# Sampling stage of a two-part convolution kernel: samples written in place into three rotating fields, inner tiles paired in a bank

## The diff under test

`S` and `sampled`, two buffers each, become one tensor `fields` with three slots, one of eight rows and two of five rows; band g uses slot g modulo 3. The samples of a tile are written over the columns of the sampling matrix they were made from, in row order (rows of 56 columns) and no longer tile after tile. In a five-row band two inner tiles put their samples into one bank, one beside the other, and one eviction of 450 columns takes both: six pieces instead of ten, at taps 0, 1, 3, 4, 6 and 7 of the step (in the last step at taps 0 to 5). Eight-row bands keep twelve pieces. The convolution reads rows of `fields`, so its result is in row order and leaves its bank in one eviction (one for each half in the last band) instead of one for each run of tiles of equal width. The second image takes its bands in the order 1, 2, 0, 3 to 7, 9, 8, so that eight-row bands fall on the eight-row slot; the first takes them 0 to 9. A wait of VectorE on the samples of band g - 2 is dropped.

```diff
...
@@ -46,7 +45,8 @@
 SRC = WIN * WIN
 START = [0] + [EDGE + TSTEP * i for i in range(TILES - 2)] + [HW - EDGE]
 SIZE = [EDGE] + [TSTEP] * (TILES - 2) + [EDGE]
-ORDER = list(range(TILES - 2)) + [TILES - 1, TILES - 2]
+ORDERS = (list(range(TILES)), [1, 2, 0, *range(3, TILES - 2), TILES - 1, TILES - 2])
+FIELDS = 3
 AXES = 2
 OFFCH = AXES * TAPS
 REP = 32
@@ -78,29 +78,40 @@
 def pieces(size):
+    if size * 2 * TSTEP * TAPS <= 512:
+        inner = [range(j, j + 2) for j in range(1, TILES - 1, 2)]
+    else:
+        inner = [range(j, j + 1) for j in range(1, TILES - 1)]
     out = []
-    for j in range(TILES):
-        n = size * SIZE[j]
-        if n * TAPS <= 512:
-            out.append((j, 0, TAPS))
+    for tiles in [range(0, 1), *inner, range(TILES - 1, TILES)]:
+        if size * TAPS * sum(SIZE[j] for j in tiles) <= 512:
+            out.append((tiles, 0, TAPS))
         else:
-            out += [(j, 0, 5), (j, 5, TAPS - 5)]
+            out += [(tiles, 0, 5), (tiles, 5, TAPS - 5)]
     return out
 def last_piece(band, tile):
-    return max(k for k, piece in enumerate(pieces(SIZE[band])) if piece[0] == tile)
+    return max(k for k, piece in enumerate(pieces(SIZE[band])) if tile in piece[0])
+def pieces_at(band, t, last):
+    n = len(pieces(SIZE[band]))
+    if n > TAPS:
+        return [t] if t < TAPS else list(range(TAPS, n))
+    at = tuple(range(n)) if last else SAMPLES_AT
+    return [at.index(t)] if t in at else []
+SAMPLES_AT = (0, 1, 3, 4, 6, 7)
 BANDS = IMAGES * TILES
 def band_of(g):
-    return ORDER[g % TILES]
+    return ORDERS[g // TILES][g % TILES]
@@ -119,19 +130,19 @@
 WINDOWS_AT = (0, 3, 6)
-def new_chunks():
+def new_chunks(order):
     need, seen = [], set()
     for s in range(TILES):
-        rows = range(START[ORDER[s]], START[ORDER[s]] + SIZE[ORDER[s]])
+        rows = range(START[order[s]], START[order[s]] + SIZE[order[s]])
         chunks = set(range(CHUNKS)) if s == 2 else {r // ROWS for r in rows}
         need.append(sorted(chunks - seen))
         seen |= chunks
     return need
-NEW_CHUNKS = new_chunks()
+NEW_CHUNKS = [new_chunks(order) for order in ORDERS]
 def ring_uses():
@@ -146,13 +157,13 @@
     for s in range(1, BANDS + 1):
         per = 1 if s < BANDS else 2
         for t in range(TAPS):
-            uses[s][t].append(("sample", s - 1, t))
+            uses[s][t] += [("sample", s - 1, k) for k in pieces_at(band_of(s - 1), t, s == BANDS)]
             if s >= 2 and t * per < TAPS:
                 share(s, t, s - 2, 0, range(t * per, min(TAPS, (t + 1) * per)))
             if s == BANDS and t in LAST_AT:
                 k = LAST_AT.index(t)
                 share(s, t, s - 1, 0, range(k * LAST_TAPS, (k + 1) * LAST_TAPS))
-        uses[s][TAPS] += [("sample", s - 1, k) for k in range(TAPS, len(pieces(SIZE[band_of(s - 1)])))]
+        uses[s][TAPS] += [("sample", s - 1, k) for k in pieces_at(band_of(s - 1), TAPS, s == BANDS)]
     share(BANDS, TAPS, BANDS - 1, 1, range(TAPS))
     return uses, work
@@ -491,8 +502,7 @@
             vp_0 = sb("vp_0", [C, PADW, PADW], scope=early)
             h_0 = sb("h_0", [C, PIX], F32R, scope=early)
             xp_0 = sb("xp_0", [C, PADW, PADW], scope=early)
-        S = sb("S", [C, s_edge + s_mid])
-        sampled = sb("sampled", [C, s_edge + s_mid])
+        fields = sb("fields", [C, s_edge + (FIELDS - 1) * s_mid])
         R_0 = sb("R_0", [OFFK, PIX], BF16)
         gT = sb("gT", [SRC, TILES, C])
         win = sb("win", [C, 2, WIN_TILES * SRC])
...
@@ -660,12 +672,15 @@
             return PAIR_FIRST.index(p) if p in PAIR_FIRST else p - 3
+        def field_of(g):
+            slot, size = g % FIELDS, SIZE[band_of(g)]
+            assert size == TSTEP or slot == 0
+            at = s_edge + (slot - 1) * s_mid if slot else 0
+            return fields[:, at:at + TAPS * size * HW].rearrange("p (t r w) -> p t r w", t=TAPS, w=HW)
         def s_of(g):
-            b = band_of(g)
-            at = 0 if g % 2 == 0 else s_edge
-            assert SIZE[b] == TSTEP or at == 0
-            return S[0:SRC, at:at + TAPS * SIZE[b] * HW].rearrange("p (t r w) -> p t r w", t=TAPS, w=HW)
+            return field_of(g)[0:SRC]
         def s_tap(q):
             return s_of(q // TAPS)[:, q % TAPS].rearrange("p r w -> p (r w)")
@@ -673,14 +688,12 @@
         def group(k):
             return range(WIN_TILES * k, min(WIN_TILES * (k + 1), TILES))
-        def samples_of(i):
-            b, at = band_of(i), (i % 2) * s_edge
-            return sampled[:, at:at + TAPS * SIZE[b] * HW].rearrange("p (t q) -> p t q", t=TAPS)
+        def across(tiles):
+            return slice(START[tiles[0]], START[tiles[-1]] + SIZE[tiles[-1]])
         def part_of(i, p):
-            rows = SIZE[band_of(i)]
             tiles = PARTS[i][p]
-            return rows * START[tiles[0]], rows * sum(SIZE[j] for j in tiles), rows
+            return across(tiles), SIZE[band_of(i)] * sum(SIZE[j] for j in tiles)
         def columns(g):
             return SIZE[band_of(g)] * HW
...
@@ -971,29 +984,26 @@
             def read_sample(i, k):
                 b = band_of(i)
-                j, t0, nt = pieces(SIZE[b])[k]
-                n = SIZE[b] * SIZE[j]
+                tiles, t0, nt = pieces(SIZE[b])[k]
+                n = SIZE[b] * sum(SIZE[j] for j in tiles)
                 act.wait_ge(slot_mm.sem, SLOT["sample", i, k] + 1)
-                src = bank[BANKS["sample", i, k][0][0]][:, 0:nt * n].rearrange("p (t q) -> p t q", t=nt)
-                at = SIZE[b] * START[j]
-                nc.scalar.activation(samples_of(i)[:, t0:t0 + nt, at:at + n], src, ACT.Copy,
-                                     scale=1.0 if i < ACT_CUTS else -1.0).then_inc(slot_read.sem, 1)
+                src = bank[BANKS["sample", i, k][0][0]][:, 0:nt * n]
+                to = field_of(i)[:, t0:t0 + nt, :, across(tiles)]
+                if len(tiles) == 1:
+                    to = to.rearrange("p t r w -> p (t r) w")
+                    src = src.rearrange("p (q w) -> p q w", w=SIZE[tiles[0]])
+                else:
+                    to = to.rearrange("p t r (j w) -> p j (t r) w", j=len(tiles))
+                    src = src.rearrange("p (j q w) -> p j q w", j=len(tiles), w=SIZE[tiles[0]])
+                nc.scalar.activation(to, src, ACT.Copy, scale=1.0 if i < ACT_CUTS else -1.0).then_inc(slot_read.sem, 1)
             def read_conv(i, p):
                 b = band_of(i)
-                _, n, rows = part_of(i, p)
-                got = bank[BANKS["conv", i, p][0][0]][:, 0:n]
-                to = rows3(d_of[i // TILES])[:, START[b]:START[b] + rows, :]
+                cols, n = part_of(i, p)
                 act.wait_ge(slot_mm.sem, SLOT["conv", i, p] + 1)
-                at = 0
-                for width, run in groupby(PARTS[i][p], key=lambda j: SIZE[j]):
-                    tiles = list(run)
-                    x, m = START[tiles[0]], rows * width * len(tiles)
-                    last = nc.scalar.activation(
-                        to[:, :, x:x + width * len(tiles)].rearrange("p r (j w) -> p j r w", w=width),
-                        got[:, at:at + m].rearrange("p (j r w) -> p j r w", r=rows, w=width), ACT.Copy)
-                    at += m
-                last.then_inc(slot_read.sem, 1)
+                nc.scalar.activation(rows3(d_of[i // TILES])[:, START[b]:START[b] + SIZE[b], cols],
+                                     bank[BANKS["conv", i, p][0][0]][:, 0:n].rearrange("p (r w) -> p r w", r=SIZE[b]),
+                                     ACT.Copy).then_inc(slot_read.sem, 1)
             def distances(q):
                 act.wait_ge(bc_mm.sem, q + 1)
@@ -1367,9 +1377,6 @@
             def step(g, t):
                 q = g * TAPS + t
                 if g < BANDS and t < TAPS:
-                    if t == 0 and g >= 2:
-                        dve.wait_ge(slot_mm.sem, SLOT["sample", g - 2, last_piece(band_of(g - 2), TILES - 1)] + 1)
                     product(q)
                 if ACT_CUTS <= g < BANDS and t:
                     cut(q - 1)
@@ -1592,22 +1599,25 @@
             def samples(i, k):
                 b = band_of(i)
-                j, t0, nt = pieces(SIZE[b])[k]
+                tiles, t0, nt = pieces(SIZE[b])[k]
                 bank_free("sample", i, k)
-                pe.wait_ge(win_read.sem, WIN_GROUPS * i + j // WIN_TILES + 1)
-                mm(bank[BANKS["sample", i, k][0][0]][:, 0:nt * SIZE[b] * SIZE[j]], gT[:, j, :],
-                   s_of(i)[:, t0:t0 + nt, :, START[j]:START[j] + SIZE[j]], start=True, stop=True).then_inc(slot_mm.sem, 1)
+                pe.wait_ge(win_read.sem, WIN_GROUPS * i + tiles[-1] // WIN_TILES + 1)
+                n = nt * SIZE[b] * SIZE[tiles[0]]
+                for u, j in enumerate(tiles):
+                    last = mm(bank[BANKS["sample", i, k][0][0]][:, u * n:(u + 1) * n], gT[:, j, :],
+                              s_of(i)[:, t0:t0 + nt, :, across((j,))], start=True, stop=True)
```

(18 more changed lines are left out.)

## The program it belongs to

```python
x = x + L0_conv_ref(_gn(x), ...)          # dynamic-weight convolution block
x = x + L1_conv_ref(_gn(x), ...)          # deformable convolution block

offset = conv3x3(x, offset_w) + offset_b  # dy, dx of each of 9 taps
y0, x0 = floor(py), floor(px); ty, tx = py - y0, px - x0
samp = corner(y0, x0, (1-ty)*(1-tx)) + corner(y0, x0+1, (1-ty)*tx) \
     + corner(y0+1, x0, ty*(1-tx)) + corner(y0+1, x0+1, ty*tx)
out = einsum('bkhwc,ock->bohw', samp, weight)
out = relu(group_norm(out) * gn_gamma + gn_beta)
```

## The kernel as it stood

| | us |
|---|---|
| median of 3 runs (lowest 589.76) | 589.97 |
| the profiled execution, span of its slowest core | 588.3 |
| spans of its eight cores | 583.8 to 588.3 |
| busy there: TensorE, VectorE, ScalarE, GpSimd | 487.2, 362.2, 347.4, 190.9 |
| of the stretch 480 to 520 us (40 us): TensorE, VectorE, ScalarE, GpSimd | 38.32, 26.63, 37.49, 14.88 |

### One profiled run, no edit

The page is one execution under the profiler, slowest core; times in us unless marked ns, Lnnn a source line. Parts: engine busy times, 40 slices in busy tenths (PEclk is TensorE's granted clock), DMA queues, the critical chain, the costliest instruction groups (busy, mean ns, idle before and its releaser), DMA issues.

```text
span 588.3 us, 7803 instructions; the slowest of 8 cores (583.8 to 588.3 us)
## 1 busy us (share of the span) xinstructions
PE 487.2 (83%) x2454; PEld 306.5 (52%) x2454; DVE 362.2 (62%) x815; ACT 347.4 (59%) x805; POOL 190.9 (32%) x404
## 2 busy tenths in 40 slices
PE   0498617899961799788999887999999999999990
PEld 0343202455541434466777665554567667876760
DVE  3403205599999768875776897352665666666504
ACT  1274400243333101798899896675898899999823
POOL 1000000177676226565543362130321344221000
PEclk9999957999995799789999999999999999999995
DMA  8766540421000000000000000000000002000002
GB/s 184 200 151 142 142 106 0 110 60 42 22 0 0 3 1 14 10 1 2 1 0 2 2 1 3 1 10 5 10 1 0 2 2 109 2 1 1 1 0 114
DMA packets 10405, 21.44 MB, mean 36 GB/s; under 512 B 3189, under 2 KB 5257, under 8 KB 10232
## 3 DMA queue, kind: packets, MB, share of 16 engines
q1 hardware_dynamic: 10360, 20.89, 13.8%
HBM read 5.27 MB, written 3.21 MB: 14 GB/s over the span
## 4 chain that ended last, share of the span: by engine, by line
PE 47%; DVE 15%; ACT 15%; SPq 9%; issue 8%; DMA 3%; POOL 1%; ACTq 0%; POOLq 0%; DVEq 0%
PE pair L1599 9%; PE pair L1610 8%; SPq L757 8%; PE pair L1638 6%; PE pair L1583 6%; ACT pair L1001 5%; PE pair L1566 4%; PE pair L1567 3%; ACT S L1005 3%; ACT sampled L979 3%; PE pair L1621 3%; PE pair L1530 3%; DMA stage<-xp 2%; DVE S L1338 2%; DVE S L1348 2%
## 5 line engine op out<-in xcount | busy, mean ns | idle before, releaser
L1001 ACT ACTIVATE pair<-pair 121x560 f32<-121x560 f32 (+1 forms) x180 | 124.0, 689 | 35.5 <-PE pair L1638 35.2
L1599 PE MATMUL pair<-S,gT 121*128 121x225 f32 (+3 forms) x416 | 131.3, 399 | 1.2 <-DVE S L1348 0.5
L1338 DVE SCALAR_TENSOR_TENSOR S<-pair,S 121x280 f32<-121x280 f32 (+1 forms) x180 | 86.7, 481 | 73.5 <-ACT S L1005 72.4
L1610 PE MATMUL pair<-sampled,def_w 128*128 128x280 f32 (+2 forms) x378 | 123.8, 416 | 0.7 <-ACT sampled L979 0.7
L979 ACT ACTIVATE sampled<-pair 128x225 f32<-128x225 f32 (+2 forms) x208 | 83.8, 404 | 14.7 <-PE pair L1599 13.6
L1229 DVE SCALAR_TENSOR_TENSOR xp<-pair,gw,vp 128x448 f32<-128x448 f32 x119 | 77.4, 678 | 12.6 <-PE pair L1567 11.7
L1005 ACT ACTIVATE S<-pair 121x280 f32<-121x280 f32 (+1 forms) x180 | 78.7, 437 | 0.1
L1610 PEld LDWEIGHTS pair<-sampled,def_w 128*128 128x128 f32 x378 | 69.6, 190 | 13.8 <-issue 1.5
L1599 PEld LDWEIGHTS pair<-S,gT 121*128 121x128 f32 x416 | 67.2, 190 | 13.6 <-ACT sampled L979 3.4
L835 POOL TENSOR_TENSOR y_im<-y_im,xp 128x448 f32<-128x448 f32 x42 | 44.8, 1067 | 53.2 <-DVE xp L1235 47.8
L835 POOL TENSOR_TENSOR xp<-xp 128x448 f32<-128x448 f32 x42 | 46.3, 1102 | 32.1 <-DVE xp L1235 28.0
(11 more groups left out here) (155 smaller groups left out, 659.4 us busy)
## 6 DMA issues: line engine op xcount, KB each, us to landing
stage<-xp SPq DMA_DIRECT2D x48, 130.2 KB, 2.6
stage<-xp SPq DMA_DIRECT2D x72, 72.2 KB, 2.1
x<-in_x SPq DMA_DIRECT2D x2, 896.0 KB, 7.8
out<-d_im SPq DMA_DIRECT2D x1, 1568.0 KB, 5.2
x<-in_x SPq DMA_DIRECT2D x2, 672.0 KB, 9.4
out<-vp SPq DMA_DIRECT2D x3, 448.0 KB, 3.6
def_w<-in_def_w SPq DMA_DIRECT2D x1, 576.0 KB
sel<-in_sel SPq DMA_DIRECT2D x1, 429.6 KB
```

The source lines that it names most:

```text
L1001: nc.scalar.activation(both, both, ACT.Abs).then_inc(ax_ready.sem, 1)
L1338: nc.vector.scalar_tensor_tensor(to, bank[2 * (q % 2) + 1][0:SRC, 0:columns(q // TAPS)], -1.0, to, ALU.add, ALU.mult).then_inc(p_ready.sem, 1)
L1599: mm(bank[BANKS["sample", i, k][0][0]][:, 0:nt * SIZE[b] * SIZE[j]], gT[:, j, :], s_of(i)[:, t0:t0 + nt, :, START[j]:START[j] + SIZE[j]], ...
L1610: last = mm(bank[BANKS["conv", i, p][0][0]][:, 0:n], def_w[:, t, :], samples_of(i)[:, t, at:at + n], start=t == 0, stop=t == TAPS - 1)
```

## On the chip

The edit cost 2.6% of the run time.

The changed kernel took 604.62 us (median of 4 runs, 604.08 to 605.4), the one before 589.91: 1.0255 times as long, 95% interval 1.0239 to 1.027. It is slower by 14.7 us. Some executions of a kernel are longer because the cores of one die are granted a lower clock; the ratios here leave those out, and so can differ a little from the quotient of the medians.

A forecast was written before the change was run, and what follows sets the result against it. The prediction took nearly saturated TensorE to set the sampling stage's steady step; of about 15 us saved on ScalarE, 0.3 to 0.4 us per five-row band plus about 1 us at the end, 6 to 7 us, gave 583.5 us (573 to 594).

The forecast's parts named there:

- uneven steps: Rival, sampling stage: three sample-less steps a band stay at 1.10 us, 19 us lost, 7 regained, 602 us; chance 0.06.
- the last step: End of the sampling stage: samples are ready sooner, gaining about 1 us.
- the same products run, only grouped otherwise: TensorE in the sampling stage: the change takes no column from it, so its work stays the same.
- a gain of 0.3 to 0.4 us a band: Five-row bands: no last sample and eviction between two bands, and relief where ScalarE is full, gain 0.3 to 0.4 us each.
- The term of ScalarE: Sample evictions: one of 450 columns takes about 540 ns instead of 2 x 369, saving 0.8 us per five-row band.
- the eviction of the convolution in one piece: ScalarE, each five-row band: one eviction of 280 columns takes about 0.41 us instead of 0.53 us for three.

## Afterwards

### Why the prediction was wrong

The main cause: the pieces are spread unevenly over the nine steps of a band (one step for each tap of the convolution), and TensorE, busy for 38.3 of 40 us in a late stretch before the change, stands idle in the light places. Two inner tiles in one piece put two products of samples into one tap, three taps get none, and the last piece has moved away from the end of the band. Pairing alone, put into the kernel before, made it about 2% slower (602.2 us against 590.3). The changed kernel with pairing taken out took 593.7 us instead of 604.6, so about 11 of the 14.7 us go with the pairs.

Which part of that is which: with only the last piece put back to the end of the band the kernel took 599.7 us, 5.0 less. With the other pieces moved to other taps as well, each pair still in one tap, it took 595.3. With the last piece back and the two products of a pair in neighbouring taps, from the fifth band on, it took 596.2. The seventeenth of the twenty bands, on each kernel's slowest core, shows the same by the starts of TensorE's products: 11.95 us before, 13.26 with the change, 12.93 with the last piece back, 12.75 with the pieces moved, 12.21 with the pairs split, 11.98 without pairs. So the uneven placement costs the larger part; the shared bank and the longer eviction, which the moved and the split kernel keep, are left with some 2 us at most (595.3 and 596.2 against 593.7).

- The forecast was 583.5 us, 573 to 594; 604.6 were measured. The direction was wrong. The way to the slower side that the forecast named, uneven steps, 602 us, is in the main what happened, and it had been given 6%. That its time came so near is in part luck: it was 19 us lost in three light steps a band, less 7 regained. Pairing cost about 11 us, of the gain only some 1 us in the last step shows, and the order of the bands, which the forecast did not price, cost about 2.
- The step that failed: "the same products run, only grouped otherwise", from which the forecast took it that TensorE would be no worse off. The sum of its work is the same (busy 487.2 us before, 489.3 after), but it can't run ahead of the loop: the hats (the products that spread the offsets) of tap t + 2 need the bank that VectorE's product of tap t frees, and that product waits for ScalarE's hat, which stands in line behind the eviction of the pair. In a late band the step with a pair took 1.51 us and the step without a sample behind it 1.16, though its own work is 0.71. From 290 to 560 us TensorE waited 9.9 us for VectorE's product, 5.9 before.
- Not every light step is held at 1.10 us, as the named rival had it: in the same late band the second one, behind a long step with a pair and transposes, took 0.74 us. The second hole lies at the end of the band, where the transposes of the source windows wait for a copy out of their only bank: 10.4 us in the same stretch, 2.1 before. The forecast had counted that place as a gain of 0.3 to 0.4 us a band, since no sample would stand between two bands any more; but the sample there filled a wait that stays. With the last piece put back behind the last tap, that wait fell to 5.7 us and 5 us came back (599.7 us).
- The Trainium skill, Perfetto Trace Analysis, section Optimization Strategy, says that a gap repeating on the engine that should be saturated can mean that buffers are too few. After the change a gap of 0.46 to 1.00 us stands ahead of the last transposes in four late bands running, and the sources have one bank there; the trace agrees as far as it goes, but no run here gave them a second, and placing a piece in the gap was enough to shrink it.
- The term of ScalarE was mis-sized. The forecast took the lengths of evictions, 369 ns each for two of 225 columns, and reckoned 0.8 us saved a band. By starts, an eviction of 225 columns holds ScalarE for 0.24 us and then the next instruction begins; one of 450 columns in place holds it for 0.52 in the rows below, and for 0.49 in the mean of those on all cores that the next instruction follows at once. These are rows of the timeline before the change:

```profile
511.69 0.36 ACT L979 ACTIVATE sampled<-pair 128x225 f32<-128x225 f32 x1
511.93 0.41 ACT L1005 ACTIVATE S<-pair 121x280 f32<-121x280 f32 x1
```

  and after it:

```profile
517.96 0.62 ACT L998 ACTIVATE fields<-pair 128x450 f32<-128x450 f32 x1 [0.17 <-PE pair L1608]
518.48 0.39 ACT L1015 ACTIVATE fields<-pair 121x280 f32<-121x280 f32 x1
```

  Two of 0.24 us against one of 0.49 to 0.52: pairing in place gives ScalarE nothing. Its busy time, 347.4 us before and 349.6 after, says the same. Written densely, in the kernel before with pairs, 450 columns hold it for 0.44 in the mean, still only some 0.05 us less than two of 225. The same forecast read TensorE by starts and ScalarE by lengths.
- Right in size was the eviction of the convolution in one piece, forecast at 0.41 us and measured at 405 ns. So was the last step: from the first product of the last band to the end the changed kernel took 43.7 us against 44.7 before (medians of eight cores), the 1 us forecast there, though no run shows it apart.
- The rest of the loss, 0.52% without pairs, is for the larger part the order of the bands. With the old order in both images and no pairs the kernel stood at 1.0019 of before; the new order of the second image alone cost nothing (0.9992). What is left is the first image, whose second eight-row band now comes last instead of second to last. By the starts of its bands the kernel without pairs took 17.0 us for the eleventh band and 14.7 for the twelfth, the one before with only the second image's order changed 14.7 and 12.3. That the large band's samples were hidden before in a stretch that waits for the second image (bands of 21 to 24 us), and now fall behind it, is argued from these starts; no run moved that band alone.

### What to carry to other kernels

In a software pipeline like this one the engine that sets the pace needs its work even over the steps, not only small in sum: where its operands come round through other engines with two buffers, a light step may not be able to start the next one early. Ahead of grouping work into fewer pieces, write down each step's work on that engine, and look at what the pieces that move away were filling. Price an instruction by the distance to the next start on a full engine; its recorded length can also hold a tail that overlaps the next instruction, as 0.36 us recorded against 0.24 to the next start here.

### What had not been expected of the hardware

Writing the same columns into rows of 56, over the matrix they were made from, instead of densely into a buffer of their own made ScalarE's evictions longer: 360 columns 509 ns against 477, 450 columns 622 against 558, and 225 columns 399 ns against 366, over whole executions. With these longer evictions, but without pairs and with the old order of bands, the kernel was 0.19% slower than before; its three slots, single eviction of the convolution and dropped wait are in that number too.
